# The last query tile's rows of maxima in two batches of two units instead of four of one

**Trace summary.** One profiled execution on the slowest core, in us unless ns is written; L12 is line 12 of the kernel. 1 busy time (PEld: TensorE's weight loads), 2 busy tenths in 40 slices (PEclk: granted clock), 3 DMA queues, 4 the chain that ended last, 5 costly groups with the idle time before them and its releaser, 6 DMA issues.

```text
span 244.4 us, 8224 instructions; the slowest of 8 cores (243.0 to 244.4 us)
## 1 busy us (share of the span) xinstructions
PE 234.4 (96%) x3345; PEld 170.9 (70%) x3345; DVE 171.9 (70%) x470; ACT 135.0 (55%) x205; POOL 72.7 (30%) x92
## 2 busy tenths in 40 slices
PE   7999999999999999999988999999999999999984
PEld 2898488888778684637655566787777777787852
DVE  3873231777827896868689999889898988734424
ACT  3792130022874496925625567686766677755652
POOL 4000030000015268975974236222116202111100
PEclk9999999999999999999999999999999999999999
DMA  5999991000000517720380064322000000000002
GB/s 101 296 320 271 290 323 62 21 0 3 1 0 0 150 53 197 196 54 0 76 245 13 6 165 111 80 50 43 3 3 3 6 4 3 3 3 3 3 1 89
DMA packets 20247, 19.86 MB, mean 81 GB/s; under 512 B 8178, under 2 KB 18290, under 8 KB 20082
## 3 DMA queue, kind: packets, MB, share of 16 engines
q1 hardware_dynamic: 20210, 19.33, 28.8%
HBM read 10.24 MB, written 0.52 MB: 44 GB/s over the span
## 4 chain that ended last, share of the span: by engine, by line
PE 76%; DVE 14%; ACT 3%; DMA 3%; issue 2%; POOL 1%; SPq 0%; ACTq 0%; DVEq 0%
PE ps L1162 14%; PE ps L1328 14%; PE ps L1251 12%; PE ps L1361 11%; DVE pm L946 6%; PE ps L1375 5%; PE ps L1226 3%; PE ps L1146 3%; PE ps L1423 3%; PE ps L1389 3%; POOL hml L492 1%; DMA x<-in_x 1%; DMA region_k<-hml 1%; PE ps L1267 1%; DVE ps L943 1%
## 5 line engine op out<-in xcount | busy, mean ns | idle before, releaser
L679 ACT ACTIVATE region_p<-ps 128x1024 f32<-128x1024 f32 x80 | 71.1, 936 | 43.8 <-PE ps L1328 34.3
L946 DVE TENSOR_REDUCE pm<-ps 128x1 f32<-128x512 f32 x112 | 69.3, 655 | 9.6 <-PE ps L1251 7.0
L1251 PE MATMUL ps<-region_k,qst 96*32 96x512 bf16 (+3 forms) x640 | 47.8, 353 | 2.5 <-DVE pm L946 1.3
L500 POOL TENSOR_TENSOR region_p<-region_p,seen 128x128 int32<-128x128 int32 x48 | 20.9, 457 | 68.3 <-ACT region_p L679 68.3
L1328 PEld LDWEIGHTS ps<-qst,region_k 98*128 98x128 bf16 x640 | 35.5, 98 | 8.2 <-issue 5.1
L1328 PE MATMUL ps<-qst,region_k 98*128 98x128 bf16 (+3 forms) x640 | 40.3, 212 | 0.0
L1361 PE MATMUL ps<-region_p,vu 128*17 128x128 f32 (+3 forms) x1280 | 37.7, 258 | 0.5 <-DVE region_t L985 0.5
L1361 PEld LDWEIGHTS ps<-region_p,vu 128*17 128x17 f32 x1280 | 30.8, 97 | 7.8 <-ACT region_p L679 1.3
L1251 PEld LDWEIGHTS ps<-region_k,qst 96*32 96x32 bf16 x640 | 14.1, 94 | 19.1 <-DVE pm L943 6.1
L943 DVE CUSTOM_DVE_ANT_0 ps<-ps,masks 128x128 f32<-128x128 f32 (+3 forms) x48 | 23.4, 498 | 3.9 <-PE ps L1251 3.6
L463 POOL TENSOR_TENSOR region_p<-region_p,region_r 128x1024 f32<-128x1024 f32 x4 | 9.4, 2362 | 38.7 <-ACT region_p L590 38.7
(11 more groups left out here) (145 smaller groups left out, 310.3 us busy)
## 6 DMA issues: line engine op xcount, KB each, us to landing
region_k<-hml SPq DMA_DIRECT2D x24, 256.0 KB, 3.1
region_r<-in_rope SPq DMA_DIRECT2D x1, 2048.0 KB, 15.3
x<-in_x SPq DMA_DIRECT2D x7, 256.0 KB, 6.3
qst<-hml SPq DMA_DIRECT2D x24, 64.0 KB, 2.9
region_k<-in_wvT_a SPq DMA_DIRECT2D x1, 1024.0 KB, 11.2
region_k<-in_wkT_a SPq DMA_DIRECT2D x1, 1024.0 KB, 13.2
region_k<-in_woT_a SPq DMA_DIRECT2D x1, 1024.0 KB, 17.2
region_k<-in_wq_a SPq DMA_DIRECT2D x4, 256.0 KB, 12.1
```

Source lines behind the costliest of these rows:

```text
L500: last = pool.tensor_tensor(tile, tile, seen[:, :].unsqueeze(1).to_broadcast([P, HG, OT]), ALU.mult)
L679: act.activation(prob[:, s % SLOTS_P, :, :, off:].rearrange("p k h t -> p (k h) t"), ps[:, bank:bank + 2, :].rearrange("p b (h t) -> p (b ...
L946: dve.tensor_reduce(to, bank[:, 0:keys], AX.X, ALU.max).then_inc(mx_done, 1)
L1251: last = pe.matmul(ps[h * COLS:(h + 1) * COLS, bank, 0:keys], qst[0:KROWS, j, head_of(u, h), a * OT:(a + 1) * OT], kst[0:KROWS, head_of(u, ...
```

**Starting point.**

| what | value |
| --- | --- |
| time, median of 3 runs | 245.8 us (245.34 to 246.15) |
| the profiled execution: its time, and the span of its slowest core | 246.23 us, 244.4 us |
| PE busy | 234.4 us (96%) |
| DVE busy | 171.9 us (70%) |
| ACT busy | 135.0 us (55%) |
| granted TensorE clock | 0.999 to 1.000 on all cores |
| maxima, DVE reduce of 512 keys (L946) | 112 times, 655 ns each on average |
| maxima, DVE with the mask added (L943) | 48 times, 498 ns |
| maxima, PE score products (L1251) | 640 times, 47.8 us busy |
| one batch of rows of one unit, as at 212 us | DVE 0.19 (`nm`), PE 0.27 (transpose), DVE 0.28 (`m_high`), DVE 0.34 (`m_row`) us |

**Task.**

```python
def _L0_attn_b_ref(x, wq_w, wq_b, wk_w, wk_b, wv_w, wv_b, wo_w, wo_b):
    ...
    q = apply_rope(q, pos, ROPE_BASE)
    k = apply_rope(k, pos, ROPE_BASE)
    ...
    scores = jnp.einsum('bnqh,bnkh->bnqk', q, k) / scale
    causal = jnp.tril(jnp.ones((l, l), bool))
    scores = jnp.where(causal, scores, jnp.finfo(scores.dtype).min)
    attn = jax.nn.softmax(scores, axis=-1)
    ctx = jnp.einsum('bnqk,bnkh->bnqh', attn, v)
    ctx = ctx.transpose(0, 2, 1, 3).reshape(b, l, D)
    return ctx @ wo_w + wo_b
```

**Modification.** Tile 3's four batches of rows (one unit each, eight rows of `nm`) become two (two units each, sixteen rows). The leads of those batches, counted in steps ahead of the batch's first step, were 6, 8, 8 and 8 and are 8 and 8; the deadlines of the maxima of tile 3 were steps 42, 48, 56 and 64 and are 40 and 56. The plan of the maxima follows from these deadlines. The ring of banks has two items fewer. In `weigh`, for the first query tile alone, the waits that stood at the first of a unit's two steps (where no product is issued) are left to the second.

```diff
-ROWS = [(0, 0, 2), (0, 2, 2), (1, 0, 2), (1, 2, 2), (2, 0, 2), (2, 2, 2), (3, 0, 1), (3, 1, 1), (3, 2, 1), (3, 3, 1)]
+ROWS = [(0, 0, 2), (0, 2, 2), (1, 0, 2), (1, 2, 2), (2, 0, 2), (2, 2, 2), (3, 0, 2), (3, 2, 2)]
...
-MAX_LEAD = [0] * ROWS_AHEAD + [3, 8, 8, 6, 6, 8, 8, 8]
+MAX_LEAD = [0] * ROWS_AHEAD + [3, 8, 8, 6, 8, 8]
...
         maxima_rows(7)
-        maxima_rows(8)
-        maxima_rows(9)
...
             off = step_offset(s)
-            if s == FIRST_OF[j, u] and u % PAIR == 0 and n >= 1:
+            first, end = s == FIRST_OF[j, u], s == LAST_OF[j, u]
+            if j == 0 and not end:
+                return
+            if (end if j == 0 else first) and u % PAIR == 0 and n >= 1:
                 pe.wait_ge(o_done, n)
-            if s == 0:
+            if s == LAST_OF[0, 0]:
                 pe.wait_ge(kq_used, KQ_ITEMS * (GROUPS - 1))
             pe.wait_ge(p_ok, s + 1)
             if hidden_after(s):
                 pe.wait_ge(hid_ok, HIDDEN[s])
-            first, end = s == FIRST_OF[j, u], s == LAST_OF[j, u]
```

**Predicted.** The prediction saw TensorE and VectorE both nearly full, with VectorE setting steps 16 to 40 after the change. Its terms, +3.7 - 2.4 - 0.3 = +1.0 us, gave 246.7 us, between 245.0 and 248.2.

**After the run.** Slower: a run takes 1.6% more time than it did.

The changed kernel took 250.03 us (median of 4 runs, 248.15 to 250.24), against 245.87 us for the kernel before in the same runs: a ratio of 1.0156, 95% interval 1.0112 to 1.0200. It is slower by some 4.2 us, which is above the top of the predicted range (248.2).

What follows compares the result with a forecast made beforehand.

Steps and rivals of the forecast that it cites:

- The schedule: Maxima in steps 16 to 40, 40 to 56, 56 to 64: some 56, 32, none in place of 43, 30, 15.
- Steps 40 to 56: Stage with 32 maxima in place of 30, claimed to stay about level.
- Steps 16 to 40: Stage of 31.1 us: VectorE's 34.7 us of work, above TensorE's 33.7, sets its length, +3.7 us.
- Steps 56 to 64: Stage of 10.6 us: TensorE loses 3.0 us of work, but ScalarE is held for 8.2 us, so -2.4 us.
- The two batches fewer: Last query tile: four short VectorE operations (about 1.1 us with the reduce) and two TensorE transposes saved, -0.3 us on the path.
- The waits moved in the first query tile: First query tile: changed waits free nothing, as the next instruction waits for the same or more.
- The rival named for the other side: VectorE's slack takes 13 maxima, TensorE's work only moves, two transposes and their stalls go: 244.9 us; chance of faster 0.27.

**Why the direction was right and the size was not.**

The prediction said 246.7 us, slower by about 1 us. Measured were 250.03 against 245.87 us, slower by 4.2 us. The main cause is the schedule: the earlier deadlines put 56 maxima into steps 16 to 40 in place of 43, and those steps took 36.6 us in place of 31.1, while steps 56 to 64, left with none in place of 15, gave back 2.6 us (10.6 to 8.0). With the deadlines alone moved and the four batches kept, the kernel took 249.3 us against 245.6, so the size of the batches isn't the cause.

1. The schedule. Forecast as 56, 32 and 0 maxima in steps 16 to 40, 40 to 56 and 56 to 64, in place of 43, 30 and 15. The plan has just these. Steps 40 to 56 were to stay level, and did (21.7 us in both).

2. Steps 16 to 40, forecast +3.7 us, measured +5.5. This is the step that failed. The forecast added up VectorE's work in the stage, 34.7 us, saw that it was more than TensorE's 33.7, and took it for the length of the stage. (34.7 less 31.1 is 3.6; with that the terms sum to +0.9, which gives the 246.7 us stated.) The work was right: VectorE was busy 34.5 us. The stage took 36.7 on the same core, as the two engines, loaded to nearly the same, wait for each other. They pass three PSUM banks back and forth, in the order of the program: weight loads of the maxima's products waited 3.9 us for VectorE's work on maxima in this stage, where before none did, and VectorE still waited 1.8 us for products. What the number of banks does to it was not tested, nor a more even order of the same 56 maxima. With VectorE relieved (maxima off the diagonal over half the keys) the stage took 33.4 us, against 30.6 in the kernel before with the same relief. So at most 2.8 of the 5.5 us are TensorE's own, 0.22 us for each of 13 maxima (0.2 was estimated), and at least 2.7 come from VectorE. The forecast had put VectorE's limit only 1.0 us above TensorE's.

3. The cost of a maximum isn't a constant. Two steps with 0, 3, 4, 5 and 6 maxima took 2.0, 2.4, 2.8, 3.1 and 3.5 us on average; at the same place of the kernel, one maximum more in steps 16 to 56 cost 0.4 us, and taking them out of steps 56 to 64 gave back 0.2 each. A variant of the changed kernel with two batches and deadlines at steps 42 and 58 had 51 maxima in steps 16 to 40, and they took 35.1 us with VectorE busy 90% of it; steps 16 to 64 took 66.7 us, against 66.3 with the change and 63.4 before. A milder packing didn't give the loss back in proportion: the variant took 248.9 us, where 246.3 to 248.3 had been expected.

4. Steps 56 to 64, forecast -2.4 us, measured -2.6. The forecast held that TensorE would save 3.0 us and ScalarE's exponentials would keep part of it. With half the exponentials of these steps left out they took 7.5 us in place of 8.0: TensorE saved 3.1, and ScalarE kept 0.5. The mechanism was right and small: TensorE's own scores and weighted values stand close behind.

5. The two batches fewer, forecast -0.3 us. The same schedule with four batches took 66.9 us from step 16 to 64, with two 66.3: 0.6 us were saved, more than forecast, most of it in steps 40 to 56. (VectorE's saving was put at 1.1 us; the times of one batch, 0.19, 0.28 and 0.34 us, give 1.6 for two, and the pages show 2.0: 171.9 to 169.9 us.)

6. The waits moved in the first query tile. Forecast to free nothing; steps 0 to 8 took 22.54 us before and after.

7. Not foreseen: the slowest core. The stages above, in which the batches' saving is contained, make +2.9 us, which is what the median core shows (243.3 to 246.2 us). The slowest core went from 244.4 to 248.3. In the profiled run TensorE of one core stopped for 1.5 us in the midst of four equal products, with no semaphore to wait for. The timeline of TensorE on that core (the 1.5 us are those of its weight loads, the last row) and on another at the same point of the program:

```profile
159.60 0.39 PE L1249 MATMUL ps<-region_k,qst 96*32 96x512 bf16 x1
161.18 0.81 PE L1249 MATMUL ps<-region_k,qst 96*32 96x512 bf16 x11 [1.20 <-issue]
161.18 0.57 PEld L1249 LDWEIGHTS ps<-region_k,qst 96*32 96x32 bf16 x10 [1.49 <-issue]
```

```profile
158.68 1.03 PE L1249 MATMUL ps<-region_k,qst 96*32 96x512 bf16 x12
```

Over the four runs of the changed kernel the slowest core was 2.1, 2.2, 1.3 and 0.2 us above its median; over the runs of the kernel before, 0.2 to 1.1. The run without a straggler took 248.15 us. So about 1 of the 4.2 us (an estimate from these distances) is the slowest core's distance from the others. That a stall made it is shown in the profiled run alone; whether such stalls are more frequent with the change, and why they come, stays open.

The rival named for the other side, that VectorE has slack enough and TensorE's work is only moved (244.9 us), fell too: VectorE had no such slack (relieving it took 3.2 us off steps 16 to 40), and TensorE's work, up to 0.22 us a maximum where it went, came back as 0.17 (2.6 us for 15) where it left.

**What to carry to other kernels.**

Where two engines that hand a few buffers to each other are both near 90% busy, the sum of either one's work is a floor and not a forecast: here 34.5 us of work took 36.7. A busy share doesn't settle which of the two is the limit; taking work from one of them alone does (3.2 us of the stage went with VectorE's). Before moving work between stages, put a price on it in each, as the slope of stage time by load: a maximum cost 0.42 us in the stage it entered (5.5 for 13) and gave back 0.17 in the one it left. Saving a few short operations (0.6 us for two batches) isn't worth an earlier deadline if that deadline makes the schedule uneven.

**What the runs showed of the hardware.**

- A reduction of 512 PSUM keys took 683 ns on average in the kernel before (from 126 to 206 us), one of 256 keys 419 ns in the changed kernel with relief: 1.03 ns a key and some 155 ns fixed. Halving the keys took away 39%, not half. The relieved kernel's row:

```profile
L944 DVE TENSOR_REDUCE pm<-ps 128x1 f32<-128x256 f32 x40 | 15.6, 419 | 5.9 <-PE ps L1249 5.3
```

  The Trainium skill, "VectorE: DVE Perf Modes", section "The TRN2 errata", gives 120 cycles plus one for each element at 0.96 GHz for an operand from PSUM, which makes an estimate of 658 and 392 ns; the trace is 25 and 27 ns longer.

- The stall of TensorE came at the same place of its instruction stream in different runs: ahead of its 1,635th weight load in the changed kernel, in the profiled run and again in the run with half of the exponentials left out (1.6 and 1.9 us from one weight load to the next), and ahead of the 1,636th in the kernel before with VectorE relieved (2.2 us on one core, 1.2 on another). In the first two the 16,384-byte packet of the instruction queue that came just ahead began 11.1 and 11.4 us after the start of step 16, against 8.8 to 9.8 us on the seven other cores of the changed kernel. In all four stalls the weight load came 1.4 to 1.5 us after this packet had ended, and on no core of the changed kernel less than 1.2 us after it. On none of the 8 cores of the kernel before was there such a stall. That the instructions came late is the reading that fits; that it is the cause wasn't tested. The Trainium skill, "Runtime: NRT & Kernel Launch", section "Instruction fetch mechanics", says that instructions are refilled in blocks of 16 KiB while the engine runs, and that crossing a boundary is mostly hidden. The packet size agrees; if the reading is right, the crossing wasn't hidden on these cores.
